# GpSimd's order in a slot, and the place of the silu product's transposes, in the first stage of a four-stage transformer block

## The chip, the cores and the metric

The kernel runs on 1 core of one Trainium2 chip. The metric is the device time of one execution in microseconds (us), lower is better. Engines are TensorE (PE in the rows), VectorE (DVE), ScalarE (ACT), GpSimd (POOL) and SyncE (SP), which here only issues transfers.

## The reference

Four residual stages work on x of 4 x 512 tokens of 512 features. The change is in the first one, a gated mixture with the context as its keys and weights:

```python
# first stage: hidden = layernorm(x); Wg = Wu = Wd = ctx (4 experts of 512 x 512)
for e in range(E):
    g = silu(einsum('bsd,fd->bsf', hidden, ctx[e]))
    u = einsum('bsd,fd->bsf', hidden, ctx[e])
    y = einsum('bsf,df->bsd', g * u, ctx[e])
    out = where(expert_ids == e, y, out)
x = x + tanh(g_xattn[0]) * out
# second stage: x + tanh(g_ffn[0]) * down(silu(gate) * up), weights and inputs
#   quantized in blocks of 32 to a tiny float
# then an attention over ctx, and a mixture of 64 experts with 6 per token
```

Since Wg and Wu are the same tensor, one product z serves both: the product behind it is silu(z) * z.

## The kernel before, in words

The tokens of the first stage are sorted by expert into 19 slots of 128 rows (`SLOTS`), so that each slot meets one expert. A slot j goes through all engines:

- GpSimd gathers its rows (`gather`, L676, an indirect transfer), five slots ahead.
- ScalarE measures mean and variance of slot j + 4 (`measure`, L1817 to L1819).
- GpSimd turns the variance into a scale and an offset: `deviation`, three instructions on 128 x 1 (L683, L684, L685). It waits for the measure.
- ScalarE applies them (`normal_h`, L1787), which waits for the deviation.
- TensorE transposes the rows (`turn_h`, L1420), ScalarE evicts them (`ht`, L1792).
- TensorE forms z (`z`, L1431: four fp32 products, eight records in the trace), ScalarE its silu (`silu`, L1797), VectorE the product silu(z) * z (`product`, L1005).
- TensorE transposes that product (`turn_a`, L1440), ScalarE evicts it (`at`, L1802), TensorE forms the second products (`y`, L1447), ScalarE evicts those (`y`, L1807), and GpSimd scatters them to DRAM (`scatter`, L706).

The same slots also quantize the weights of the second stage, one tile n of 128 x 1536 in each of 16 slots ("tiled" ones: all but 6, 12 and 18). SyncE loads a tile three ahead (`load_w`, L529 to L531), once the multiply of the last tile that had its buffer is done. VectorE finds block maxima (`top`, L963) and scales (`scales`, L969, L972). GpSimd multiplies the tile by the inverse scales (`normal`, L691), which waits for L972. ScalarE squares it (`square`, L1813), which waits for the multiply. VectorE rounds, clips and rescales (`push`, L978, and `pull`, L984, L987, L990). SyncE transposes the result by transfers (`turn_w`, L544, L546).

No planner sets the order: each engine's program is written out by hand in a loop over slots. In slot j these are:

- TensorE: z(j + 1), turn_a(j), turn_h(j + 2), y(j).
- ScalarE: silu(j + 1), at(j), ht(j + 2), square of the next tile, y(j), normal_h(j + 3), measure(j + 4).
- VectorE: scales of tile n + 1, top of n + 2, product(j + 1), push and pull of n.
- GpSimd: deviation(j + 3), multiply of tile n + 1, scatter(j - 1), gather(j + 5).
- SyncE: a load of x in slots 1 to 8, load_w of n + 3, turn_w of n.

The second stage begins when the last slot's second products are evicted and scattered: it reads the scattered sums back from DRAM and adds them to x.

Of the kernel before, what the change touches and what calls it, by code (L numbers as in the profile page):

```python
# [22 lines left out]
KD = D // P  # L23
# [4 lines left out]
SLOTS = NT + E0 - 1  # L28
# [28 lines left out]
def need(eng, sem, value):  # L57

    if isinstance(value, int) and value <= 0:
        return  # L60
    eng.wait_ge(sem, value)
# [36 lines left out]
def build(nc, x, ids, ctx, g_xattn, g_ffn, w_gate, w_up, w_down, gamma, gate_w, bias,  # L98
# [9 lines left out]
    with ExitStack() as st:  # L108
# [3 lines left out]
        def sem(name):  # L112
            return st.enter_context(nc.semaphore(name))
# [48 lines left out]
        def bank(n, m=1):  # L162
            return PS[:, 512 * n:512 * (n + m)]
# [14 lines left out]
        h_turned, ht_out, z_done, sil_ready = sem("h_turned"), sem("ht_out"), sem("z_done"), sem("sil_ready")  # L178
        a_ready, a_turned, at_out, y_done, y_out = (sem(n) for n in ("a_ready", "a_turned", "at_out", "y_done", "y_out"))
# [64 lines left out]
        def blocks(a, n=BLK):  # L244
            return a.rearrange("p (b n) -> p b n", n=n)

        def spread(a, n=BLK):
            return a.unsqueeze(2).to_broadcast([a.shape[0], a.shape[1], n])
# [66 lines left out]
        def tile_at(j):  # L315

            return j - j // 6
# [206 lines left out]
        with nc.Block() as block:  # L524
# [128 lines left out]
            def _(pool):  # L653
# [20 lines left out]
                def gather(j):  # L674
                    need(pool, h_turned, j - HR + 1)
                    pool.indirect_dma_start(hin[:, j % HR, :], None, x_rows,  # L676
                                            bass.IndirectOffsetOnAxis(ap=token[:, j:j + 1], axis=0)).then_inc(h_in[j % HR], 16)

                def deviation(j):

                    r = j % 4
                    pool.wait_ge(h_stats, j + 1)
                    own.link(pool.tensor_scalar(hrs[:, r, 0:1], hmv[:, r, 1:2], EPS, None, ALU.add))  # L683
                    own.link(pool.tensor_tensor(hrs[:, r, 0:1], hrs[:, r, 0:1], neg_half[:, 0:1], ALU.pow))  # L684
                    pool.tensor_scalar(hrs[:, r, 1:2], hmv[:, r, 0:1], hrs[:, r, 0:1], -1.0, ALU.mult, ALU.mult).then_inc(h_rstd, 1)  # L685

                def normal(n):

                    pool.wait_ge(winv_ready, n + 1)
                    need(pool, wu_ready, n - 1)  # L690
                    pool.tensor_tensor(blocks(wy[:, n % 2, :]), blocks(wraw[:, n % 2, :]), spread(winv[:, n % 4, :]),  # L691
                                       ALU.mult).then_inc(wy_ready, 1)
# [9 lines left out]
                def scatter(j):  # L702
                    if j == 0:
                        pool.wait_ge(target_ready, 1)
                    pool.wait_ge(y_out, j + 1)
                    pool.indirect_dma_start(gain, bass.IndirectOffsetOnAxis(ap=target[:, j:j + 1], axis=0),  # L706
                                            ysb[:, j % 2, :], None).then_inc(y_stored[j % 2], 16)

                for j in range(SLOTS):
                    if j + 3 < SLOTS:  # L710
                        deviation(j + 3)
                    if j == SLOTS - 1:
                        scatter(j - 1)
                    if j in TILED and tile_at(j) + 1 < NT:
                        normal(tile_at(j) + 1)
                    if 0 < j < SLOTS - 1:
                        scatter(j - 1)
                    if j + HR < SLOTS:
                        gather(j + HR)
# [96 lines left out]
                for s in range(STEPS4):  # L816
# [3 lines left out]
                    for h in range(2):  # L820
                        last = pool.tensor_tensor(prob[s % 4][:, h, :], prob[s % 4][:, h, :],  # L821
                                                  rec[:, s % 4, h:h + 1].to_broadcast([P, D]), ALU.mult)
# [567 lines left out]
            def _(pe):  # L1390
# [18 lines left out]
                for i in range(NT):  # L1409
                    last = pe.matmul(bank(3)[:, 0:3 * SLOTS], at_row[:, i, :], picks[:, i].rearrange("p n j -> p (n j)"),  # L1410
                                     start=(i == 0), stop=(i == NT - 1))
# [4 lines left out]
                def turn_h(j):  # L1416
                    pe.wait_ge(h_ready, j + 1)
                    need(pe, ht_out, j)
                    for k in range(KD):
                        last = pe.transpose(bank(0)[:, k * P:(k + 1) * P], hin[:, j % HR, k * P:(k + 1) * P], ident[:, :])  # L1420
                    last.then_inc(h_turned, 1)

                def expert(j):

                    return pe.value_load(whose[0:1, j:j + 1], min_val=0, max_val=E0 - 1)

                def z(j, e):
                    pe.wait_ge(ht_out, j + 1)
                    need(pe, a_ready, j - 1)
                    for k in range(KD):  # L1430
                        last = pe.matmul(bank(2 + j % 2), hT[:, j % 2, k * P:(k + 1) * P],  # L1431
                                         CT[:, bass.ds(e, 1), k, :].rearrange("p a s -> p (a s)"),
                                         start=(k == 0), stop=(k == KD - 1))
                    last.then_inc(z_done, 1)

                def turn_a(j):
                    pe.wait_ge(a_ready, j + 1)
                    need(pe, at_out, j)
                    for k in range(KD):
                        last = pe.transpose(bank(1)[:, k * P:(k + 1) * P], prod[:, j % 2, k * P:(k + 1) * P], ident[:, :])  # L1440
                    last.then_inc(a_turned, 1)

                def y(j, e):
                    pe.wait_ge(at_out, j + 1)
                    need(pe, y_out, j - 1)
                    for k in range(KD):
                        last = pe.matmul(bank(4 + j % 2), aT[:, j % 2, k * P:(k + 1) * P],  # L1447
                                         CT[:, bass.ds(e, 1), k, :].rearrange("p a s -> p (a s)"),
                                         start=(k == 0), stop=(k == KD - 1))
                    last.then_inc(y_done, 1)  # L1450
# [7 lines left out]
                pe.wait_ge(ct_out, NT)  # L1458
                unread(2)
                turn_h(0)  # L1460
                z(0, expert(0))
                turn_h(1)
                for j in range(SLOTS):
                    if j + 1 < SLOTS:
                        z(j + 1, expert(j + 1))
                    turn_a(j)
                    if j + 2 < SLOTS:
                        turn_h(j + 2)
                    y(j, expert(j))
# [592 lines left out]
```

## Time and profile before

| | us |
|---|---|
| median of 3 runs | 973.14 |
| lowest, highest | 972.37, 976.75 |
| profiled execution | 973.88 |
| its span, first to last instruction | 972.1 |
| TensorE busy in the span | 888.7 (91%) |
| VectorE busy | 649.9 (67%) |
| GpSimd busy | 603.1 (62%) |
| ScalarE busy | 416.7 (43%) |

Rows of the trace give a start in us from the span's first instruction, a duration, the engine, the line of the kernel, the operation and its output and input; in brackets stands how long the engine was idle ahead of it and what released it. PEld is TensorE's weight load. The mean granted clock of TensorE over the span is 0.98 of its full speed.

### The profile page before, as it was taken

The numbers are of one execution on the slowest core, as the hardware profiler recorded it, in microseconds if no ns is written. First come the engines' busy times: TensorE is split into PE (matmuls) and PEld (weight loads), VectorE is DVE, ScalarE is ACT, GpSimd is POOL, SyncE is SP. The second block draws the span as 40 slices with busy tenths as digits, with TensorE's granted clock in tenths as the row PEclk, the third lists the DMA queues.
The fourth block names the chain that finished last, engine by engine and source line by source line (L and its number), as shares of the span: only waits on it lengthen the run. The fifth ranks groups of instructions, "written<-read, shape, count | busy, mean of one in ns | idle before, by whom it ended". The sixth has DMA issues, their size and how long they took to land.

```text
span 972.1 us, 14969 instructions
## 1 busy us (share of the span) xinstructions
PE 888.7 (91%) x5010; PEld 422.3 (43%) x5010; DVE 649.9 (67%) x1094; ACT 416.7 (43%) x971; POOL 603.1 (62%) x550
## 2 busy tenths in 40 slices
PE   5999989968999999899999999988999999999980
PEld 4444444423444434454455455334545454544430
DVE  5797988758999997888888887971333333333412
ACT  4566666315555543666666654332212121211100
POOL 4587877448899997887777751124355555554340
PEclk9999999999999999999999999999999999999995
DMA  8488674492223334510003019869999999999878
GB/s 290 120 249 252 205 189 131 100 181 55 56 54 62 66 60 96 199 41 23 23 23 123 30 44 344 311 218 292 351 333 330 328 335 326 331 327 336 255 128 199
DMA packets 130858, 180.17 MB, mean 185 GB/s; under 512 B 75312, under 2 KB 75456, under 8 KB 130400
## 3 DMA queue, kind: packets, MB, share of 16 engines
q1 hardware_dynamic: 114112, 135.43, 44.9%
q0 software_dynamic: 16672, 43.79, 18.9%
q8 instruction: 42, 0.69, 0.3%
q14 instruction: 32, 0.26, 0.1%
HBM read 130.72 MB, written 35.48 MB: 171 GB/s over the span
## 4 chain that ended last, share of the span: by engine, by line
PE 48%; POOL 20%; issue 12%; ACT 6%; DMA 6%; DVE 6%; POOLq 0%; DVEq 0%; ACTq 0%; SPq 0%
PE PS L1729 10%; PE PS L1553 6%; PE PS L1524 6%; PE PS L1540 6%; PE PS L1747 6%; POOL ARENA L762 4%; POOL ARENA L769 4%; POOL XNT L691 3%; PE PS L1697 3%; PE PS L1447 3%; PE PS L1487 2%; DMA ARENA<-rows,idx 2%; PE PS L386 2%; PE PS L1431 2%; PE PS L1508 1%
## 5 line engine op out<-in xcount | busy, mean ns | idle before, releaser
L821 POOL TENSOR_TENSOR ARENA<-ARENA 128x512 f32<-128x512 f32 x128 | 130.6, 1044 | 41.3 <-DVE ARENA L1135 41.3
L1487 PE MATMUL PS<-SLAB,ARENA 128*128 128x512 bf16 x512 | 118.3, 386 | 11.6 <-DVE ARENA L1062 9.1
L1917 ACT ACTIVATE ARENA<-PS,ARENA 128x512 f32<-128x512 f32 x128 | 86.7, 685 | 38.1 <-DVE ARENA L1129 38.1
L2017 ACT ACTIVATE ARENA<-PS 128x192 f32<-128x192 f32 x48 | 15.9, 331 | 195.7 <-PE PS L1729 195.7
L1342 DVE TENSOR_TENSOR ARENA<-PS,ARENA 128x384 f32<-128x384 f32 x48 | 26.8, 558 | 105.0 <-ACT ARENA L2017 105.0
L861 POOL DMA_INDIRECT out<-ARENA,idx x32 | 45.7, 1429 | 63.3 <-DMA out<-ARENA,idx 48.8
L1487 PEld LDWEIGHTS PS<-SLAB,ARENA 128*128 128x128 bf16 x512 | 49.7, 99 | 77.6 <-issue 22.1
L854 POOL DMA_INDIRECT ARENA<-rows,idx x64 | 59.9, 935 | 36.7 <-issue 14.9
L1447 PE MATMUL PS<-CT,XNT 128*128 x152 | 70.2, 605 | 12.0 <-ACT XNT L1802 12.0
L1129 DVE TENSOR_REDUCE ARENA<-PS 128x2 f32<-128x1024 f32 x64 | 75.5, 1219 | 8.1 <-PE PS L1524 8.1
L1357 DVE TENSOR_SCALAR ARENA<-PS,ARENA 96x512 f32<-96x512 f32 x64 | 45.1, 743 | 50.8 <-issue 25.5
L861 POOL DMA_INDIRECT odd_sum<-ARENA,idx x32 | 45.6, 1425 | 48.0 <-DMA odd_sum<-ARENA,idx 46.0
L1870 ACT ACTIVATE ARENA<-PS 128x512 f32<-128x512 f32 x64 | 38.2, 596 | 84.7 <-PE PS L1487 84.7
L762 POOL TENSOR_TENSOR ARENA<-ARENA 128x1024 f32<-128x1024 f32 x32 | 61.5, 1923 | 16.7 <-DVE ARENA L1071 14.2
L1431 PE MATMUL PS<-CT,ARENA 128*128 x152 | 70.2, 606 | 1.6 <-ACT ARENA L1792 1.6
L1729 PE MATMUL PS<-SLAB,ARENA 128*32 128x384 f32 x720 | 67.5, 492 | 0.8 <-issue 0.8
L1540 PEld LDWEIGHTS PS<-ident,ARENA 128*128 128x128 f32 x512 | 54.7, 140 | 29.1 <-POOL ARENA L821 24.2
L1540 PE MATMUL PS<-ident,ARENA 128*128 128x128 f32 x512 | 64.7, 278 | 0.9 <-POOL ARENA L821 0.8
L1524 PE MATMUL PS<-ARENA 64*128 64x512 f32 x256 | 64.4, 617 | 1.0 <-DMA ARENA<-in_ctx 0.7
L1508 PE MATMUL PS<-SLAB,ARENA 128*128 128x512 bf16 x256 | 58.6, 379 | 4.6 <-DMA ARENA<-ARENA 2.3
L1553 PE MATMUL PS<-XNT,CT 128*64 128x512 f32 x256 | 61.8, 604 | 0.8 <-ACT XNT L1926 0.8
L769 POOL TENSOR_TENSOR ARENA<-ARENA 128x1024 bf16<-128x1024 fp8e4 x32 | 60.6, 1913 | 2.7 <-DVE ARENA L1076 2.7
(282 smaller groups left out, 1752.8 us busy)
## 6 DMA issues: line engine op xcount, KB each, us to landing
SLAB<-in_L_ffn_w_gate SPq DMA_DIRECT2D x30, 384.0 KB, 19.0
SLAB<-in_L_ffn_w_up SPq DMA_DIRECT2D x30, 384.0 KB, 20.6
X<-in_L_ffn_w_down SPq DMA_DIRECT2D x14, 768.0 KB, 21.8
SLAB<-in_L_ffn_w_down SPq DMA_DIRECT2D x10, 768.0 KB, 21.6
CT<-in_L_ffn_w_gate SPq DMA_DIRECT2D x16, 384.0 KB, 18.4
CT<-in_L_ffn_w_up SPq DMA_DIRECT2D x16, 384.0 KB, 19.2
X<-in_ctx SPq DMA_DIRECT2D x4, 1024.0 KB, 8.1
XNT<-in_L_ffn_w_gate SPq DMA_DIRECT2D x16, 256.0 KB, 2.8
```

The costliest lines, as they stand in the source:

```text
L762: pool.tensor_tensor(blocks(iy[:, h, :]), blocks(inter[:, par, h, :]), spread(iinv[:, h, :]), ALU.mult).then_inc(iy_ready, 1)
L769: pool.tensor_tensor(blocks(qi[:, par, h, :]), blocks(ic[:, h, :]), spread(im[:, par, h, :]), ALU.mult).then_inc(iq_ready, 1)
L821: last = pool.tensor_tensor(prob[s % 4][:, h, :], prob[s % 4][:, h, :], rec[:, s % 4, h:h + 1].to_broadcast([P, D]), ALU.mult)
L861: pool.indirect_dma_start((out, odd_sum)[e % 2], bass.IndirectOffsetOnAxis(ap=idx[0:CAP, e:e + 1], axis=0), ob[e % OR][0:CAP, :], None, co ...
L1431: last = pe.matmul(bank(2 + j % 2), hT[:, j % 2, k * P:(k + 1) * P], CT[:, bass.ds(e, 1), k, :].rearrange("p a s -> p (a s)"), start=(k == ...
L1447: last = pe.matmul(bank(4 + j % 2), aT[:, j % 2, k * P:(k + 1) * P], CT[:, bass.ds(e, 1), k, :].rearrange("p a s -> p (a s)"), start=(k == ...
L1487: last = pe.matmul(bank(b), QT[:, par, k * P:(k + 1) * P], w[:, k, c * D:(c + 1) * D], start=(k == 0), stop=(k == KD - 1))
L1524: last = pe.matmul(bank(2 * (s % 2) + h), qn[rows_h, i % 2, c * P:(c + 1) * P], keys4[rows_h, i % 4, :], start=True, stop=True)
L1540: last = pe.transpose(bank(turned_bank(s, h))[:, k * P:(k + 1) * P], prob[s % 4][:, h, k * P:(k + 1) * P], ident[:, :])
L1553: last = pe.matmul(bank(VBANK)[h * DH:h * DH + DH, :], CT[:, b, k, r * P + h * DH:r * P + h * DH + DH], PT[h][i % 2][:, k, :], start=(k == ...
L1729: last = pe.matmul(bank(2 + j % 2)[QW * b:QW * (b + 1), 0:2 * F1].rearrange("p (n f) -> p n f", n=2), bT[:, k, P * j + QW * b:P * j + QW * ...
L1917: last = act.activation(prob[s % 4][:, h, :], bank(2 * (s % 2) + h), ACT.Exp, bias=nmax[:, s % 4, h:h + 1], accum_out=esum[:, s % 4, h:h + 1])
```

## The change

On GpSimd, the multiply of the next weight tile goes ahead of the deviation in each slot. On TensorE, the first products of slot j + 1 are issued in two halves, and the transposes of slot j's silu product stand between them.

```diff
                 for j in range(SLOTS):
-                    if j + 3 < SLOTS:
-                        deviation(j + 3)
                     if j == SLOTS - 1:
                         scatter(j - 1)
                     if j in TILED and tile_at(j) + 1 < NT:
                         normal(tile_at(j) + 1)
+                    if j + 3 < SLOTS:
+                        deviation(j + 3)
                     if 0 < j < SLOTS - 1:
                         scatter(j - 1)
                     if j + HR < SLOTS:
...
-                def z(j, e):
-                    pe.wait_ge(ht_out, j + 1)
-                    need(pe, a_ready, j - 1)
-                    for k in range(KD):
+                def z(j, e, part):
+                    if part[0] == 0:
+                        pe.wait_ge(ht_out, j + 1)
+                        need(pe, a_ready, j - 1)
+                    for k in part:
                         last = pe.matmul(bank(2 + j % 2), hT[:, j % 2, k * P:(k + 1) * P],
                                          CT[:, bass.ds(e, 1), k, :].rearrange("p a s -> p (a s)"),
                                          start=(k == 0), stop=(k == KD - 1))
-                    last.then_inc(z_done, 1)
+                    if part[-1] == KD - 1:
+                        last.then_inc(z_done, 1)
...
-                z(0, expert(0))
+                z(0, expert(0), range(KD))
                 turn_h(1)
                 for j in range(SLOTS):
                     if j + 1 < SLOTS:
-                        z(j + 1, expert(j + 1))
+                        z(j + 1, expert(j + 1), range(KD // 2))
                     turn_a(j)
+                    if j + 1 < SLOTS:
+                        z(j + 1, expert(j + 1), range(KD // 2, KD))
                     if j + 2 < SLOTS:
                         turn_h(j + 2)
                     y(j, expert(j))
```

## Rows read from the trace of the kernel before

**Rows 1.** Busy time by stretch: start and end, length, then each engine

```profile
core 0: us, PE busy (x) PEld busy (x) DVE busy (x) ACT busy (x) POOL busy (x), PEclk, DMA share, GB/s
36.28:192.03 155.75, 144.17 (x427) 69.73 (x428) 135.53 (x123) 95.39 (x177) 114.14 (x90) 1.00 0.68 185
```

**Rows 2.** Waits in 36 to 192 us: waiter, releaser, total us, times, longest

```profile
ACT ARENA L1813 <- POOL XNT L691: 38.2, 14, 3.0
PE PS L1447 <- ACT XNT L1802: 12.0, 19, 0.9
```

**Rows 3.** Order of time, GpSimd and VectorE, one slot: start, duration, instruction

```profile
62.20 2.76 POOL L691 TENSOR_TENSOR XNT<-XNT,ARENA 128x1536 f32<-128x1536 f32 x1
...
64.07 2.51 DVE L978 SCALAR_TENSOR_TENSOR ARENA<-ARENA,XNT 128x1536 f32<-128x1536 bf16 x1
...
65.14 2.41 POOL L706 DMA_INDIRECT gain<-ARENA  x1 [0.17 <-issue]
...
66.61 1.76 DVE L984 SCALAR_TENSOR_TENSOR ARENA<-ARENA 128x1536 bf16<-128x1536 bf16 x1
...
67.85 1.39 POOL L676 DMA_INDIRECT ARENA<-in_x,ARENA  x1 [0.30 <-issue]
...
68.41 0.56 DVE L987 TENSOR_SCALAR ARENA<-ARENA 128x1536 bf16<-128x1536 bf16 x1
...
69.00 0.96 DVE L990 TENSOR_TENSOR ARENA<-ARENA 128x1536 bf16<-128x1536 bf16 x1
...
69.54 0.57 POOL L683 TENSOR_SCALAR ARENA<-ARENA 128x1 f32<-128x1 f32 x1 [0.31 <-ACT ARENA L1819]
...
70.12 0.19 DVE L972 TENSOR_SCALAR ARENA<-ARENA 128x48 int16<-128x48 int16 x1
70.20 0.57 POOL L684 TENSOR_TENSOR ARENA<-ARENA,neg_half 128x1 f32<-128x1 f32 x1
...
70.88 0.27 POOL L685 TENSOR_SCALAR ARENA<-ARENA 128x1 f32<-128x1 f32 x1
70.91 1.75 DVE L963 TENSOR_REDUCE ARENA<-XNT 128x48 f32<-128x1536 f32 x1 [0.60 <-DMA XNT<-in_L_ffn_w_down]
71.10 2.76 POOL L691 TENSOR_TENSOR XNT<-XNT,ARENA 128x1536 f32<-128x1536 f32 x1
```

**Rows 4.** Two lines over the whole span: duration in ns, min/median/max

```profile
L978 DVE SCALAR_TENSOR_TENSOR ARENA<-ARENA,XNT x16: 1751/3000/4093, 36.3 to 182.8; 128x1536 f32<-128x1536 bf16 x16
...
L706 POOL DMA_INDIRECT gain<-ARENA x19: 962/2410/2425, 47.3 to 192.3; - x19
```

**Rows 5.** Order of time, the ramp (slot 1), and slots 6 and 7

```profile
41.58 0.19 DVE L972 TENSOR_SCALAR ARENA<-ARENA 128x48 int16<-128x48 int16 x1
...
43.19 0.23 POOL L683 TENSOR_SCALAR ARENA<-ARENA 128x1 f32<-128x1 f32 x1 [7.34 <-ACT ARENA L1819]
...
90.43 0.99 POOL L676 DMA_INDIRECT ARENA<-in_x,ARENA  x1 [0.30 <-issue]
...
95.25 0.23 POOL L683 TENSOR_SCALAR ARENA<-ARENA 128x1 f32<-128x1 f32 x1 [3.83 <-ACT ARENA L1819]
```

**Rows 6.** TensorE and ScalarE, a slot late in the stage; L1447 over the span

```profile
L1447 PE MATMUL PS<-CT,XNT x152: 592/592/692, 36.3 to 190.7; 128*128 x152
...
165.78 3.70 PE L1447 MATMUL PS<-CT,XNT 128*128 x8 [0.59 <-ACT XNT L1802]
...
172.75 0.60 PE L1440 MATMUL PS<-ident,XNT 128*128 128x128 f32 x4
...
172.94 0.60 ACT L1797 ACTIVATE ARENA<-PS 128x512 f32<-128x512 f32 x1 [1.07 <-PE PS L1431]
...
173.18 0.60 PE L1420 MATMUL PS<-ident,ARENA 128*128 128x128 f32 x4
...
173.44 0.59 ACT L1802 ACTIVATE XNT<-PS 128x512 f32<-128x512 f32 x1
...
174.17 3.70 PE L1447 MATMUL PS<-CT,XNT 128*128 x8 [0.39 <-ACT XNT L1802]
...
191.34 0.69 ACT L1807 ACTIVATE ARENA<-PS,tgate 128x512 f32<-128x512 f32 x1 [3.87 <-PE PS L1447]
```

## The prediction

> **What bounds the kernel now.** I first read the table by stretch. The stretch of the slots runs from the first second product (36.28) to the end of the last eviction (192.03): TensorE is busy for 144.17 of 155.75 us at a granted clock of 1.00, and VectorE for 135.53 [rows 1]. Two engines near full, so the question is what sets the step from slot to slot. The waits of that stretch name two places [rows 2]: ScalarE's weight squares (L1813) wait 38.2 us for GpSimd's multiply (L691), and TensorE's second products (L1447) wait 12.0 us for ScalarE's eviction (L1802), 0.63 per slot.
>
> The order of time of one slot shows why [rows 3]. GpSimd's multiply starts at 62.20 and again at 71.10: a step of 8.90. Between, GpSimd has no gap above 0.31; it runs multiply, scatter, gather and the three tiny instructions of a deviation end to end. But several of these are stretched. VectorE's L978 needs 1.75 us at the least and 3.00 in the median [rows 4]; started under the multiply at 64.07, it ends at 66.58, which is 1.62 after the multiply's end at 64.96. It stood still until then. The reverse holds too: the scatter (0.96 at the least, 2.41 in the median [rows 4]) ends 0.97 after L978 does, and L683 (0.23 where nothing is beside it [rows 5]) takes 0.57, and ends 0.15 after L990 does [rows 3]. So GpSimd and VectorE's four instructions L978, L984, L987, L990 exclude each other, and the one that started first finishes. VectorE's L963 at 70.91 runs at its usual length beside the multiply: it isn't in this.
>
> The loop is then: multiply, L978, L984, L987, L990, and only then the deviation and the next multiply: 8.9. The profile puts the deviation's start down to ScalarE's measure, but without L990 it would have ended only 0.35 earlier.
>
> TensorE has a floor of its own, seen where GpSimd does not hold it up [rows 6]: second products at 165.78 and 174.17, a step of 8.39. It is 6.97 for the two sets of products (165.78 to 172.75), and 1.42 from there to the next second products: silu starts 0.19 later, the eviction of the transposes 0.50 after that, the products 0.73 after that. The four transposes of the silu product (0.43 from 172.75 to 173.18) lie inside this 1.42 and cost nothing.
>
> **The TensorE edit.** It takes these transposes out of the 1.42 and puts them between the halves of the first products. It pays off only if the 1.42 gets shorter. It does not: ScalarE still runs silu(j+1) ahead of the eviction at(j), silu(j+1) needs the whole of z(j+1), and the eviction starts 0.50 after silu as before. So the floor becomes 8.39 + 0.43 = 8.82. The wait that moves to the middle, for product(j), is met: VectorE ends it several us ahead. Behind that wait now stand the second half of z, turn_h and y; nobody else waits for it. Below: 0 if this is hidden, which would need a step set by another engine; above: 0.43 in each of some 17 slots.
>
> **The GpSimd edit.** The multiply no longer waits for the deviation, so not for ScalarE's measure. It waits for VectorE's scales (L972, ending at 70.31 in the shown slot) and could start 0.7 earlier than 71.10. Likewise in the ramp, where the deviation waited 7.34 for ScalarE: the multiply starts when L972 ends, near 41.85 [rows 5]. No DMA of the step itself moves; scatter and gather stand behind both as before, and SP's next weight load, which waits for the multiply, goes with it. What is late next is the deviation. It now stands directly behind the multiply, where L978 is already waiting. From the multiply's recorded end, as 0:
> - L978 takes over and ends at 1.62. L683, issued at 0.08, ends at 1.77 [rows 3].
> - L984 runs to 3.43. L684, issued at 1.86, waits for that and ends near 3.95 (0.15 later, plus the 0.34 by which it is longer than L683).
> - L987 follows to 4.38. L685, issued at 4.06, ends near 4.58. L990 runs to 5.41.
> - The scatter, issued at 4.75, ends 0.97 after L990: 6.38. The gather, with nothing beside it, takes 0.99 [rows 5] after a gap of 0.30: 7.67.
> - The next multiply starts at 7.97 and ends at 10.73.
>
> A step of 10.73 against 8.90. It holds itself up: the next weights are ready 5.95 after the multiply (64.96 to 70.91), and L963, L1005 bring L978 to 8.26, when the multiply already runs. ScalarE's normal_h waits for the deviation, its measure ends near 7.17, second products start near 8.27: TensorE waits some 2 us a slot and ScalarE is not the bound.
>
> Bounds: no row shows the three small instructions between these four. Below, they are never held: multiply 2.76, deviation 1.27 (0.23 + 0.57 + 0.27 and gaps), scatter 2.41, gather 1.39 and gaps of 0.08, 0.17, 0.30, 0.30 give 8.68, and TensorE's 8.82 decides. Above, none gets in until L990 has ended at 4.96: deviation to 6.15, scatter, gather, and a step of 11.8. I take 10.73, as the scatter's row is the nearest: it got in at the end of the one instruction that ran, with L984 starting 0.03 later.
>
> In this sum each small instruction holds VectorE up only from about its start to its write, some 0.5 us for the three. The Trainium skill, page "SBUF — State Buffer", section "Who interferes with whom", says that the pair of ports is held for the whole instruction by whoever issues first. L978 behind the multiply agrees; for these three no row shows it. By it they would hold VectorE for all of their 1.07 us, the step would be near 11.2, and the time some 4 us above my forecast.
>
> **The sum.** Ends of the multiply, by the same bookkeeping: slot 1 at 44.6, slot 2 at 54.5 (L685, scatter and gather held, as above), then three steps of 10.73 to slot 5: 86.7. Slot 6 has no multiply. There the deviation, scatter and gather run free, without the 3.83 wait of before [rows 5], and the multiply of slot 7 ends 14.83 after that of slot 5: 101.5. Now GpSimd is ahead of TensorE: silu(8) comes 15.87, L978 17.1 and L972's end 22.55 after slot 5's multiply, so the next multiply ends at 25.39: 10.56. In the slot after it L978 comes only 0.5 after the multiply, so only L685, scatter and gather are held: 9.9. Then 10.73 twice: 143.4 at slot 11. The second pause adds 14.83 (slot 13) and 10.56: 168.8 at slot 14. Second products of slot 15 start 9.3 later, at 178.1; from here TensorE's 8.82 leads, to 186.9 for slot 16. Before, 174.17 to the stage's end (191.34 + 0.69 = 192.03) was 17.86; with one more 0.43 the end is 205.2. That is 13.2 later. All behind it is one chain, so it moves by as much. The profiled execution took 973.88, of which the span is 972.1; the median shown is 973.14, 0.74 less. 973.14 + 13.2 = 986.3; I say 986.
>
> **Rivals.**
> 1. Not held at all, no change that can be told: the small instructions slip in at once, GpSimd's step is 8.68 and TensorE's floor of 8.82 sets every slot. It decides once deviation, scatter and gather, with their gaps, take under 6.0 us (8.82 less the multiply's 2.84). Then second products run from 36.3 + 0.43 [rows 6] by 16 x 8.82 to 177.8, + 18.29 = 196.1: 4.1 later, 977.2. For it: the scatter hardly disturbs L984. Against it: L683's 0.57 under L990. Chance 0.14.
> 2. Held longer, up to the end of L990 or with whole instructions held: steps of 11.2 to 11.8 in eight or nine slots, 991 to 996. For it: L984 follows L978 by 0.03. Chance 0.14.
> 3. Held in part (L683 and L684 get in before L978, as in the slots after a pause): steps of 9.2 to 10, 978 to 982. For it: L978 reaches the multiply's end only just after its start (8.26 against 7.97). Chance 0.10.
> 4. Faster: the eviction at(j) would have to start without silu's 0.50, as its transposes are now done early; then the step is 8.32, the slots end at 36.7 + 16 x 8.32 + 17.8 = 187.6 and the time is 968.7, or some tenths less if the multiply's earlier start shortens the ramp, if nothing holds GpSimd. Against it: ScalarE's order. Chance 0.04.
> 5. The middle transposes wait for a late product(j), so TensorE stops between halves: a part of the slots longer by up to 2 us. Chance 0.02, near 990.
>
> My forecast keeps 0.56, over 982 to 991. About half a per cent (4.9 us) is what a measurement of this kernel can tell from no change: 968.3 to 978.0. Slower: 0.56 + 0.14 + 0.10 + 0.02, and a few hundredths of rival 1, whose 977.2 lies near the edge: 0.85. Same 0.11, faster 0.04. The range takes in rival 3 and most of rival 2: 978 to 993.
>
> **What would show it.** Right: L683, L684 and L685 each 0.5 to 2 us long behind the multiply in slots 2 to 5 and 8 to 11, GpSimd's multiply every 10 to 11 us, and TensorE waiting about 2 us per slot for L1802. The TensorE step: four transposes between the halves of L1431, with 1.42 still between its end and L1447. Wrong: deviations of 1.4 us in all, steps near 8.8; a distance below 1.42 would make the TensorE step wrong, and a granted clock under 1.00 in the slots would add what nothing here prices.

## The result, and the profile after

The changed kernel took 985.73 us in the median of four runs (984.02 to 993.25), the kernel before 974.94 on the same chip: ratio 1.0126, interval 1.0089 to 1.0162. That is slower. The 986 of the prediction is met within 0.3, the move less well: it was put at 13.2 on a median of 973.14, and the two medians here lie 10.8 apart. The profiled execution took 985.36, with a span of 983.6. In the profiles the span grew by 11.5 us, the stage of the slots by 13.0: it ends at 205.05 instead of 192.03, and what follows it takes 778.6 instead of 780.1. In the profiles of the runs below, that rest takes 778 to 789; why it varies is left open.

The stage of the slots by stretch, from the first second product to the end of the last eviction, answers to [rows 1]:

```profile
core 0: us, PE busy (x) PEld busy (x) DVE busy (x) ACT busy (x) POOL busy (x), PEclk, DMA share, GB/s
36.70:205.05 168.35, 146.78 (x427) 69.14 (x428) 123.87 (x123) 96.96 (x177) 126.89 (x91) 0.99 0.66 171
```

TensorE's work grew by 2.6 us, the stretch by 12.6. VectorE got shorter by 11.7 and GpSimd longer by 12.8, with the same instructions but for one gather more in the stretch. The groups of lines of this stretch say which (busy time, mean ns), first of the changed kernel, then of the kernel before:

```profile
L978 DVE SCALAR_TENSOR_TENSOR ARENA<-ARENA,XNT 128x1536 f32<-128x1536 bf16 x16 | 35.1, 2194 | 0.0
...
L706 POOL DMA_INDIRECT gain<-ARENA x18 | 25.5, 1414 | 14.3 <-ACT ARENA L1811 11.6 <-issue 2.7
...
L684 POOL TENSOR_TENSOR ARENA<-ARENA,neg_half 128x1 f32<-128x1 f32 x15 | 20.3, 1355 | 1.3
...
L683 POOL TENSOR_SCALAR ARENA<-ARENA 128x1 f32<-128x1 f32 x15 | 13.6, 905 | 3.6 <-ACT ARENA L1823 2.5
L685 POOL TENSOR_SCALAR ARENA<-ARENA 128x1 f32<-128x1 f32 x15 | 13.5, 900 | 1.6
```

```profile
L978 DVE SCALAR_TENSOR_TENSOR ARENA<-ARENA,XNT 128x1536 f32<-128x1536 bf16 x16 | 47.5, 2966 | 0.0
L706 POOL DMA_INDIRECT gain<-ARENA x18 | 38.8, 2156 | 8.8 <-ACT ARENA L1807 5.8 <-issue 3.0
...
L684 POOL TENSOR_TENSOR ARENA<-ARENA,neg_half 128x1 f32<-128x1 f32 x15 | 8.6, 570 | 1.2
...
L683 POOL TENSOR_SCALAR ARENA<-ARENA 128x1 f32<-128x1 f32 x15 | 7.4, 495 | 20.4 <-ACT ARENA L1819 20.4
L685 POOL TENSOR_SCALAR ARENA<-ARENA 128x1 f32<-128x1 f32 x15 | 4.0, 268 | 1.6
```

The three small instructions now hold GpSimd for 47.4 us in all instead of 20.0, the scatter for 25.5 instead of 38.8. One slot shows it, in order of time, GpSimd and VectorE (answers to [rows 3]):

```profile
72.81 2.78 POOL L691 TENSOR_TENSOR XNT<-XNT,ARENA 128x1536 f32<-128x1536 f32 x1
...
73.89 3.33 DVE L978 SCALAR_TENSOR_TENSOR ARENA<-ARENA,XNT 128x1536 f32<-128x1536 bf16 x1
...
75.67 1.63 POOL L683 TENSOR_SCALAR ARENA<-ARENA 128x1 f32<-128x1 f32 x1
...
77.25 1.76 DVE L984 SCALAR_TENSOR_TENSOR ARENA<-ARENA 128x1536 bf16<-128x1536 bf16 x1
...
77.38 2.25 POOL L684 TENSOR_TENSOR ARENA<-ARENA,neg_half 128x1 f32<-128x1 f32 x1
...
79.04 0.56 DVE L987 TENSOR_SCALAR ARENA<-ARENA 128x1536 bf16<-128x1536 bf16 x1
...
79.63 0.96 DVE L990 TENSOR_TENSOR ARENA<-ARENA 128x1536 bf16<-128x1536 bf16 x1
...
79.74 1.02 POOL L685 TENSOR_SCALAR ARENA<-ARENA 128x1 f32<-128x1 f32 x1
...
80.93 1.09 POOL L706 DMA_INDIRECT gain<-ARENA  x1 [0.17 <-issue]
...
82.33 0.99 POOL L676 DMA_INDIRECT ARENA<-in_x,ARENA  x1 [0.31 <-PE PS L1420]
...
83.34 2.79 POOL L691 TENSOR_TENSOR XNT<-XNT,ARENA 128x1536 f32<-128x1536 f32 x1
```

L683 ends 0.08 after L978, L685 0.17 after L990, and L684, which takes 0.57 alone, 0.62 after L984: each small instruction gets in when a long one of VectorE ends. Scatter and gather then run free, as VectorE has only its small scales and L963 beside them, and the next multiply starts 10.53 after the last. In [rows 3] the same VectorE instructions covered other pieces: scatter and gather ran under L984 and L987, and only L683 under L990. The change spends those covers on instructions of 0.2 to 0.6 us and leaves 2.6 us of scatter and gather behind them.

How this reaches TensorE, in the order of time of ScalarE and of TensorE in that slot (second products now stand in L1449, the eviction at(j) in L1806):

```profile
80.79 0.81 ACT L1791 ACTIVATE ARENA<-ARENA 128x512 f32<-128x512 f32 x1 [2.50 <-POOL ARENA L685]
...
83.21 0.58 ACT L1801 ACTIVATE ARENA<-PS 128x512 f32<-128x512 f32 x1
83.68 0.59 ACT L1806 ACTIVATE XNT<-PS 128x512 f32<-128x512 f32 x1
```

```profile
73.87 3.69 PE L1449 MATMUL PS<-CT,XNT 128*128 x8 [2.09 <-ACT XNT L1806]
77.41 1.88 PE L1432 MATMUL PS<-CT,ARENA 128*128 x4
79.12 0.60 PE L1442 MATMUL PS<-ident,XNT 128*128 128x128 f32 x4
79.56 1.88 PE L1432 MATMUL PS<-CT,ARENA 128*128 x4
81.66 0.66 PE L1420 MATMUL PS<-ident,ARENA 128*128 128x128 f32 x4 [0.22 <-ACT ARENA L1791]
84.41 3.69 PE L1449 MATMUL PS<-CT,XNT 128*128 x8 [2.09 <-ACT XNT L1806]
```

ScalarE stands 2.50 at normal_h for the deviation, then runs it and a measure, and only then silu and at: z is done near 81.4 and silu starts at 83.21. The profile names L1806 as the releaser of the second products; what was late is the deviation. From the first second product to the last (y(0) to y(18)) the stage now takes 163.92 instead of 151.33: five of the 18 steps are 10.5 long, twelve between 8.8 and 9.0, the last is 5.04 as before.

### The profile page after: what moved, and what is told of

It is laid out like the page before. It is cut to its first block, busy times and chain, and to the rows that moved or that the text cites. A ratio compares the mean times of both kernels' runs of the same rounds, so it can differ in the third digit from the quotient of the medians.

```text
span 983.6 us, 15023 instructions
## 1 busy us (share of the span) xinstructions
PE 890.5 (91%) x5010; PEld 420.9 (43%) x5010; DVE 637.3 (65%) x1094; ACT 418.2 (43%) x971; POOL 615.2 (63%) x550
## 4 chain that ended last, share of the span: by engine, by line
PE 49%; POOL 24%; issue 9%; DMA 7%; DVE 7%; ACT 3%; POOLq 0%; DVEq 0%; SPq 0%; ACTq 0%
PE PS L1733 9%; PE PS L1751 6%; PE PS L1557 6%; PE PS L1528 6%; PE PS L1544 6%; POOL ARENA L769 4%; POOL ARENA L762 4%; DMA ARENA<-rows,idx 4%; PE PS L1432 3%; PE PS L1449 3%; PE PS L1701 3%; POOL XNT L691 3%; POOL ARENA L684 2%; PE PS L386 2%; DMA SLAB<-odd_sum 2%
## 5 line engine op out<-in xcount | busy, mean ns | idle before, releaser
L1921 ACT ACTIVATE ARENA<-PS,ARENA 128x512 f32<-128x512 f32 x128 | 86.7, 685 | 38.5 <-DVE ARENA L1129 38.5
L1449 PE MATMUL PS<-CT,XNT 128*128 x152 | 71.9, 617 | 21.5 <-ACT XNT L1806 21.5
L1432 PE MATMUL PS<-CT,ARENA 128*128 x152 | 73.2, 606 | 1.6 <-ACT ARENA L1796 1.6
```

The costliest lines, as they stand in the source:

```text
L1921: last = act.activation(prob[s % 4][:, h, :], bank(2 * (s % 2) + h), ACT.Exp, bias=nmax[:, s % 4, h:h + 1], accum_out=esum[:, s % 4, h:h + 1])
```

## The experiments

"Stage" is y(0) to y(18) in the profile of each run: 151.33 before, 163.92 after. Ratios are to the kernel before, on the same chip.

| run | TensorE edit | GpSimd | ScalarE | ratio, interval | stage |
|---|---|---|---|---|---|
| after | yes | multiply first | as before | 1.0126, 1.0089–1.0162 | 163.92 |
| e1 | no | multiply first | as before | 1.0172, 1.0133–1.0212 | 164.39 |
| e2 | yes | as before | as before | 1.0057, 1.0034–1.0081 | 155.16 |
| e3 | no | no deviations | as before | 0.9971, 0.9955–0.9988 | 147.70 |
| e4 | no | deviation last | as before | 1.0053, 1.0025–1.0082 | 156.50 |
| e5 | yes | no deviations | as before | 1.0051, 1.0026–1.0076 | 155.16 |
| e6 | yes | no deviations | at first | 0.9855, 0.9817–0.9894 | 138.85 |
| e7 | yes | multiply first, 2 small | as before | 1.0046, 1.0019–1.0072 | 155.16 |
| e8 | yes | multiply first, L978 waits | as before | 1.0059, 1.0031–1.0087 | 155.18 |
| e9 | yes | as before | at first | 0.9981, 0.9957–1.0006 | 147.99 |
| e10 | no | as before | at first | 0.9976, 0.9956–0.9996 | 150.12 |
| e11 | yes | multiply first | at first | 1.0156, 1.0120–1.0191 | 163.00 |
| e12 | yes | as before, 2 small | at first | 0.9936, 0.9907–0.9965 | 145.46 |

**The two edits apart (e1, e2).** e1 is the kernel before with the first hunk of the diff alone, e2 with the others alone.

> GpSimd's multiply first, TensorE as before. Theory (deviation held by VectorE's four instructions): multiply every 10.5 us in the held slots as with both edits, TensorE's floor back at 8.39 in the others; 8 to 9 us over the kernel before (ratio 1.008 to 1.010). Rival (the TensorE edit brings most of the loss): within 3 us of the kernel before.

> Transposes of the silu product between the halves of the first products, GpSimd's order as before. Theory: no slot under 8.83 from second products to second products, 1.42 still between the end of the first products and the second ones; 4 to 5 us over the kernel before (ratio 1.004 to 1.005). Rival (hidden behind GpSimd's step of 8.9): no change.

e2 came out as expected: every step is 8.83, every distance from z to the second products as before. From TensorE's order of time in e2:

```profile
95.75 0.60 PE L1420 MATMUL PS<-ident,ARENA 128*128 128x128 f32 x4
97.17 3.70 PE L1449 MATMUL PS<-CT,XNT 128*128 x8 [0.82 <-ACT XNT L1806]
```

e1 missed: it is as slow as both edits together, where the loss of both had been taken as the sum of the two. In a held slot its GpSimd rows are those of the changed kernel, to 0.02 us, but seven steps of TensorE are held at 10.5 instead of five. A held slot is 10.5 whatever TensorE's own floor is; a lower floor puts more slots into it, and each loses 2.1 instead of 1.7. So the costs of the two edits overlap: 13.1 and 3.8 us alone, 12.6 together. e1's median lies 17 us above before and its stage only 13 (e11: 15 and 12). In the profiles the rest lies behind the stage, which is followed by 788.2 us in e1, 786.5 in e11 and 780.1 before; why is left open, as above.

**Is it the hold (e3, e5)?** In both, no deviation is computed in the slots: slots 3 to 18 take the scale and offset of slot 2. e3 is the kernel before without them, e5 the changed kernel. Two counts of the deviations, which change to match, are not shown.

```diff
-                    if j + 3 < SLOTS:
-                        deviation(j + 3)
...
-                    r = j % 4
-                    act.wait_ge(h_rstd, j + 1)
+                    r = min(j, 2)
+                    act.wait_ge(h_rstd, min(j + 1, 3))
...
```

> The kernel before with the deviations of slots 3 to 18 left out (those slots use the scales of slot 0 to 2), so that the multiply comes first and nothing follows it. Theory: GpSimd has nothing held but scatter and gather, steps fall from 8.9 to about 8.4, which TensorE's floor sets; 3 to 4 us under the kernel before (ratio 0.996 to 0.997). Rival (the multiply and the four VectorE instructions alone fill the step): no change, steps of 8.9.

> Both edits, with the deviations of slots 3 to 18 left out (those slots use the scales of slots 0 to 2). Theory: TensorE's floor of 8.83 is all that is left, so every step is 8.83; 4 us over the kernel before (ratio 1.003 to 1.006), some 7 us over the same cut without the TensorE edit. Rival (the TensorE edit costs only together with a held GpSimd): the same as without it, 0.997.

Both as expected. Without them the stage of before falls by 3.6 to TensorE's floor, 8.39 in every slot; that of the changed kernel falls by 8.8 to 8.83 in every slot, the same as e2. What the changed kernel loses over e2 is thus its deviations. GpSimd in e3's order of time; with no deviation behind the gather the multiply waits for VectorE's scales and nothing else.

```profile
50.20 2.76 POOL L691 TENSOR_TENSOR XNT<-XNT,ARENA 128x1536 f32<-128x1536 f32 x1 [1.16 <-DVE ARENA L970]
53.12 2.55 POOL L706 DMA_INDIRECT gain<-ARENA  x1 [0.16 <-issue]
55.97 1.46 POOL L676 DMA_INDIRECT ARENA<-in_x,ARENA  x1 [0.31 <-issue]
58.60 2.76 POOL L691 TENSOR_TENSOR XNT<-XNT,ARENA 128x1536 f32<-128x1536 f32 x1 [1.17 <-DVE ARENA L970]
```

**Another place for the deviation (e4).** The kernel before with the deviation behind the gather.

```diff
-                    if j + 3 < SLOTS:
-                        deviation(j + 3)
                     if j == SLOTS - 1:
...
                         gather(j + HR)
+                    if j + 3 < SLOTS:
+                        deviation(j + 3)
```

> Deviation behind the gather, so a slot earlier against ScalarE's measure but at the same place between gather and multiply; TensorE as before. Theory (the exclusion sets the step): steps stay at 8.9 though GpSimd no longer waits for the measure; only the ramp and the two slots without a multiply gain, 1 to 4 us in all. Rival (ScalarE's measure, which the profile names as releaser, sets it): steps fall by 0.35 or more everywhere, also in the slots of 8.9.

Missed: no gain, but a loss. The steps did not fall, yet that does not tell the theories apart, as the edit brings a wait of its own, in ScalarE's order of time:

```profile
50.91 0.82 ACT L1787 ACTIVATE ARENA<-ARENA 128x512 f32<-128x512 f32 x1 [1.94 <-POOL ARENA L685]
...
53.33 0.57 ACT L1797 ACTIVATE ARENA<-PS 128x512 f32<-128x512 f32 x1
```

normal_h waits for the deviation, and silu stands behind it: the second products at 54.53 come 9.98 after the last. ScalarE's order again passes GpSimd's lateness on to TensorE. So that L990, and not ScalarE's measure, closes the loop of 8.9 before rests on [rows 3] alone, where the two lie 0.35 apart; no run separates them.

**Fewer or freed small instructions (e7, e8).** The changed kernel; e7 leaves out the 1e-5 that is added to the variance, and with it the first small instruction. e8 computes all, and lets VectorE's L978 wait for the deviation, so that the small ones run while VectorE is idle.

```diff
-                    own.link(pool.tensor_scalar(hrs[:, r, 0:1], hmv[:, r, 1:2], EPS, None, ALU.add))
-                    own.link(pool.tensor_tensor(hrs[:, r, 0:1], hrs[:, r, 0:1], neg_half[:, 0:1], ALU.pow))
+                    own.link(pool.tensor_tensor(hrs[:, r, 0:1], hmv[:, r, 1:2], neg_half[:, 0:1], ALU.pow))
```

```diff
                     dve.wait_ge(ws_ready, n + 1)
+                    need(dve, h_rstd, min(dev, SLOTS))
...
-                        push(n)
+                        push(n, j + 4)
```

> Both edits, with two tiny GpSimd instructions per deviation instead of three (the variance goes into the power without the 1e-5). Theory (each tiny instruction costs one VectorE instruction of waiting): the held steps fall from 10.5 to about 9.3; ratio 1.005 to 1.009. Rival (the deviation is held as a whole, until the last of the four has ended): the held steps shorten by no more than the instruction's own 0.3, ratio 1.011 or more.

> Both edits, and VectorE's L978 waits until the deviation behind the multiply is done. Theory (who starts first decides): the three tiny instructions take 1.3 in all again, VectorE starts 1.5 later, the held steps fall from 10.5 to about 9.7; ratio 1.007 to 1.010. Rival (VectorE's order sets the step): a wait added to VectorE lengthens the steps, ratio over 1.013.

Both stages fall to 155.2, TensorE's 8.83 in every slot, so both ratios lie below the ranges expected (1.005 and 1.007 at the least): no step of TensorE is lengthened any more, where steps shorter than 10.5 had been expected. In e7 (first rows, GpSimd and VectorE) the first small instruction gets in ahead of L977, the L978 of before; the second is held until 0.13 after that one's end, and the scatter is under the next VectorE instruction again. GpSimd's step there is 9.31, and 8.83 once it has caught up. In e8 (second) the three take 0.24, 0.58 and 0.27, L979 (the L978 of before) waits 1.80 for them, the step is 9.78, and normal_h gets its deviation early.

```profile
43.53 0.57 POOL L683 TENSOR_TENSOR ARENA<-ARENA,neg_half 128x1 f32<-128x1 f32 x1
...
44.08 1.75 DVE L977 SCALAR_TENSOR_TENSOR ARENA<-ARENA,XNT 128x1536 f32<-128x1536 bf16 x1
...
44.20 1.76 POOL L684 TENSOR_SCALAR ARENA<-ARENA 128x1 f32<-128x1 f32 x1
...
46.13 2.44 POOL L705 DMA_INDIRECT gain<-ARENA  x1 [0.17 <-issue]
```

```profile
53.61 0.24 POOL L683 TENSOR_SCALAR ARENA<-ARENA 128x1 f32<-128x1 f32 x1
53.93 0.58 POOL L684 TENSOR_TENSOR ARENA<-ARENA,neg_half 128x1 f32<-128x1 f32 x1
54.61 0.27 POOL L685 TENSOR_SCALAR ARENA<-ARENA 128x1 f32<-128x1 f32 x1
...
54.98 1.76 DVE L979 SCALAR_TENSOR_TENSOR ARENA<-ARENA,XNT 128x1536 f32<-128x1536 bf16 x1 [1.80 <-POOL ARENA L685]
```

e8's step in a slot is longer than that of [rows 3], yet it loses nothing in the stage over e2: with the pause, six slots take GpSimd 52.2 (multiplies at 50.76 and 102.92), under TensorE's 53.0 (6 x 8.83). In the changed kernel the same six take 57.8 (51.56 to 109.32), and TensorE can't hide that. So a loop of 9.8 is no loss here and one of 10.5 is.

**ScalarE's order (e6, e9 to e12).** at(j) goes ahead of silu(j + 1): in e6 with the kernel of e5 (deviations left out as there), in e9 with e2, in e10 with the kernel before, in e11 with the changed one, in e12 with e2 and the 1e-5 added on ScalarE, behind its measure, for slots 4 to 18.

```diff
+                    at(j)
                     if j + 1 < SLOTS:
                         silu(j + 1)
-                    at(j)
```

```diff
-                    own.link(pool.tensor_scalar(hrs[:, r, 0:1], hmv[:, r, 1:2], EPS, None, ALU.add))
-                    own.link(pool.tensor_tensor(hrs[:, r, 0:1], hrs[:, r, 0:1], neg_half[:, 0:1], ALU.pow))
+                    if j < 4:
+                        own.link(pool.tensor_scalar(hmv[:, r, 1:2], hmv[:, r, 1:2], EPS, None, ALU.add))
+                    own.link(pool.tensor_tensor(hrs[:, r, 0:1], hmv[:, r, 1:2], neg_half[:, 0:1], ALU.pow))
...
-                    mean_and_variance(hin[:, j % HR, :], hmv[:, j % 4, :], unread_h, centre_h).then_inc(h_stats, 1)
+                    own.link(mean_and_variance(hin[:, j % HR, :], hmv[:, j % 4, :], unread_h, centre_h))
+                    act.activation(hmv[:, j % 4, 1:2], hmv[:, j % 4, 1:2], ACT.Copy, bias=EPS).then_inc(h_stats, 1)
```

> The same cut with both edits, and ScalarE's eviction of the transposed silu product ahead of the next slot's silu. Theory (the TensorE edit fails because ScalarE runs silu first): the distance from the end of the first products to the second ones falls from 1.42 to about 0.6, TensorE's floor to about 8.0, and the steps to 8.3 to 8.4, which VectorE and the weight loads set; ratio 0.994 to 0.997. Rival (1.42 is the eviction itself): steps stay at 8.83, ratio 1.004.

e6 gained far more than expected. From its order of time, TensorE:

```profile
103.35 1.88 PE L1430 MATMUL PS<-CT,ARENA 128*128 x4
105.07 0.60 PE L1440 MATMUL PS<-ident,XNT 128*128 128x128 f32 x4
105.50 1.88 PE L1430 MATMUL PS<-CT,ARENA 128*128 x4
107.22 0.60 PE L1418 MATMUL PS<-ident,ARENA 128*128 128x128 f32 x4
107.66 3.60 PE L1447 MATMUL PS<-CT,XNT 128*128 x8
```

The eviction runs at 106.54, under the second half of z, so the second products follow the last transposes at once: 0.44 behind 107.22 instead of 1.42 behind the end of z. TensorE has no wait here, and its step is its own work, 7.75 in most slots; the floor had been expected near 8.0, and the steps at 8.3 to 8.4.

> GpSimd's order of before; the TensorE edit; and ScalarE evicts the turned product, at(j), ahead of silu(j+1). The trace without deviations showed TensorE's second products every 7.75 us with this order of ScalarE. Theory (the 1.42 behind z was ScalarE's order, and TensorE's floor is now its own work; GpSimd's loop through VectorE with the deviation behind it, 8.90 in the trace of before, decides in the slots with a multiply): second products at steps of 8.9 there, of 7.75 to 8.2 in the others, so that the six slots from one pause to the next fall from 52.06 to 50.5 to 51.5: 2 to 5 us faster than the kernel before, ratio 0.995 to 0.998. Rival (the TensorE edit costs its 0.43 a slot wherever ScalarE evicts): slower by 3 to 4 us, as the TensorE edit alone was, 1.003 to 1.006. If GpSimd's loop shrinks along with TensorE's: 0.986 to 0.990.

> The kernel before, with at(j) ahead of silu(j+1) on ScalarE and nothing else. The transposes of the product still stand behind z(j+1), so the eviction can't start until 0.43 after the end of z; it no longer waits for silu's 0.50. Theory: distance from the end of z to the second products 1.2 instead of 1.42, TensorE's floor 8.2 instead of 8.39, and silu some 0.9 later, which delays VectorE's product and, behind a multiply that holds it anyway, little else: 0 to 3 us faster, 0.997 to 1.000. Rival (the order on ScalarE is the whole gain, with or without the TensorE edit): as fast as the run with both.

> Both edits of the change, and at(j) ahead of silu(j+1) on ScalarE. Theory (a deviation behind the multiply is held until L978, L984 and L990 end, which makes a slot with a multiply 10.5 long where L978 waits for the multiply; a faster TensorE brings L978 earlier, so that more slots are held): multiply at steps of 10.5 in nearly all slots that have one ahead of them, the stage 11 to 15 us longer than before, ratio 1.011 to 1.018, so TensorE's shorter step brings nothing. Rival (the loss of the change came mostly from TensorE's longer step): no slower than before, 0.990 to 1.002.

> As the run with the TensorE edit and the new order on ScalarE, GpSimd's order of before, and ScalarE adds the 1e-5 to the variance (one more instruction of about 0.2 behind its measure), so that a deviation from slot 4 on is two small instructions on GpSimd. Theory (GpSimd's loop of 8.90 decides, with the deviation's 1.6 in it): the deviation takes 0.9 to 1.2 and the loop 8.3 to 8.6, 2 to 4 us faster than the run with three small instructions, ratio 0.990 to 0.996. Rival (the loop is closed by VectorE's L972 at 8.2, or ScalarE's measure is late by its further instruction): within 1 us of the run with three.

With the deviations back, GpSimd's loop decides in the slots with a multiply. e9 has 7.3 to 8.15 in the others and 8.9 there, as [rows 3]; its stage is 3.3 shorter, its ratio cannot be told from 1. e10 is near its expectation (8.34 instead of 8.2). By the stage the new order is worth less without the TensorE edit, 1.2 us instead of 3.3; the ratios of e10 and e9 cannot be told apart, so e10's rival is not ruled out by them. e11 has seven steps of 10.5 and three of 9.9: TensorE's shorter step brings nothing behind a held deviation. In e12 a deviation is two instructions, in GpSimd's order of time:

```profile
57.81 0.61 POOL L685 TENSOR_TENSOR ARENA<-ARENA,neg_half 128x1 f32<-128x1 f32 x1 [0.52 <-ACT ARENA L1832]
58.52 0.27 POOL L686 TENSOR_SCALAR ARENA<-ARENA 128x1 f32<-128x1 f32 x1
58.75 2.76 POOL L692 TENSOR_TENSOR XNT<-XNT,ARENA 128x1536 f32<-128x1536 f32 x1
```

The loop is 8.5 instead of 8.9 and the stage 2.5 shorter than e9's; the intervals of the two ratios overlap. e12 computes what the reference does and is faster than the kernel before and the changed one.

## The prediction, step by step: why the time came out near the forecast, and sizes that did not

**The hold.** From the end of the multiply, as 0 (75.59 in the slot shown):

| end of | predicted | measured |
|---|---|---|
| L978 | 1.62 | 1.63 |
| L683 | 1.77 | 1.71 |
| L984 | 3.43 | 3.42 |
| L684 | 3.95 | 4.04 |
| L987 | 4.38 | 4.01 |
| L685 | 4.58 | 5.17 |
| L990 | 5.41 | 5.00 |
| scatter | 6.38 | 6.43 |
| gather | 7.67 | 7.73 |
| multiply | 10.73 | 10.54 |

The mechanism was right, three sizes in it were not. VectorE is not held up by the small instructions: L984, L987 and L990 follow each other by 0.03, where 0.5 in all had been reckoned. L685 was to get in at the end of L987; it was issued while L990 ran, and ended 0.17 behind that. And the scatter, which was to be held by L990, found it done and ran free. That the step agrees within 0.2 is luck in part: the three errors nearly cancel, and the 0.19 left is mostly the gap of 0.3 ahead of the multiply, which is 0.02. Where they do not cancel it shows: the deviation ends 0.59 later than reckoned, and the second products, put at 8.27, start at 8.82.

On this the Trainium skill, page "SBUF — State Buffer", section "Who interferes with whom", has the pair held for the whole instruction by whoever issues first. By that the small ones would have delayed VectorE, and neither a gap above 0.03 nor a longer VectorE instruction shows it. In slot 1 one of them even starts first, and neither holds the other:

```profile
45.43 0.57 POOL L684 TENSOR_TENSOR ARENA<-ARENA,neg_half 128x1 f32<-128x1 f32 x1
...
45.54 1.75 DVE L978 SCALAR_TENSOR_TENSOR ARENA<-ARENA,XNT 128x1536 f32<-128x1536 bf16 x1
```

The Trainium skill, on the same page, section "A bandwidth-pool intuition that's wrong (but worth ruling out)", has a transfer issued by GpSimd blocked until some 115 ns after VectorE's end. The small ones that end 0.08 and 0.17 after it here, and 0.13 in e7, are near that; the scatter of [rows 3] ends 0.97 and L684 0.62 after it, which is about what they take alone (0.96 and 0.57).

**Which slots.** Multiplies were to end at 44.6, 54.5 and 86.7 in slots 1, 2 and 5, and 101.5, 112.1, 143.4 and 168.8 in slots 7, 8, 11 and 14. By their starts and durations they end at 45.03, 54.33, 86.13, 100.55, 112.08, 142.63 and 168.60. The ends agree better than what lies between: slots 3 to 5 and 9 to 11 took 0.4 and 0.8 less than reckoned, slots 6 to 8 and 12 to 14 each 0.6 more. The second products of slot 15 were to start at 178.1, the stage to end at 205.2: 177.92 and 205.05.

**The TensorE edit.** The floor of 8.82 (measured 8.83) and the unchanged 1.42 are in e2 in every slot. Alone it costs 3.83 in the stage, and ratio 1.0057. The prediction's sum added its 0.43 only where TensorE leads, so it did not count both edits in one slot; the expectation for e1 did, and missed.

**The rivals.** Not held (977.2) is what e7 and e8 make of the change: 155.2 in the stage, so its price was right for a kernel where the hold is gone. Faster (968.7) had the right condition, an eviction ahead of silu, and a size that was too small: with the eviction under z's second half the step is 7.75 in e6 instead of 8.32. But e11 shows that it would not have shown in this change, as the hold stays. Of the others: held steps are 10.5 to 10.7 and not 11.2 (rival 2); L683 and L684 get in before L978 only in slots 1, 8, 14 and 15, with steps of 9.29 and 8.83 behind them (rival 3); and the transposes between the halves wait nowhere (rival 5).

**What it did not price.** The prediction put no price on a granted clock under 1.00. It fell once in the stage, in the second products at 140.91, which took 5.39 instead of 3.69. At 1.00 TensorE runs at the upper of its two levels, 1.2 and 2.4 GHz; the mean of 0.68 lies between them. From the table by stretch of the changed kernel:

```profile
130.00:140.90 10.90, 8.22 (x24) 3.77 (x25) 9.54 (x9) 6.44 (x13) 10.14 (x7) 1.00 0.71 163
140.90:146.30 5.40, 5.39 (x9) 2.38 (x10) 5.33 (x4) 1.84 (x2) 5.23 (x3) 0.68 0.68 209
```

TensorE had stood for 2.10 ahead of it; three waits of 2.09 ahead of other second products were followed by 3.69. The next second products still came at a step of 10.52, so here it cost nothing.

## What to carry to other kernels

Where two engines exclude each other, a small instruction that meets a long one of the other engine costs the rest of that, so let long work lie there, take small instructions off the engine (e12), or let the other engine wait for them where it has the time (e8). When a transpose is moved earlier, move its eviction too, or the order of the engine that evicts keeps the gain: e2 lost 3.83 us of the stage, e9 with one eviction moved gained 3.34. Two edits that meet in one loop are not to be added up: 13.1 and 3.8 gave 12.6.

## What was not expected of the hardware

The hold goes one way for small instructions: beside L978, L984 and L990 three of GpSimd's on 128 x 1 took 1.0 to 2.3 us instead of 0.2 to 0.6, and L984, L987 and L990 kept their 1.76, 0.56 and 0.96 and followed each other by 0.03. L684 and L978, started 0.11 apart, did not hold each other at all. The granted clock fell to 0.68 over 5.40 us after one wait of 2.10, and not after others as long; in e11 second products took 5.14 to 5.39 behind three waits of 1.60, and 3.69 behind four others as long. What else it depends on is left open.
